# One-core graph layer with a small MLP: bias sums moved, skip tiles in four banks, counts moved, operand 3 in halves, statistics and last stores reordered

### What is the reference?

```python
xn = _layernorm(x)                                   # x: 1250 x 512
q, k, v = ((xn @ W + b).reshape(n, 4, 512) for W, b in ((Wq, bq), (Wk, bk), (Wv, bv)))
alpha = einsum('ehc,ehc->eh', q[dst], k[src]) / sqrt(512)      # 20000 edges, dst sorted
attn = softmax of alpha over the edges of each dst
agg = segment_sum(attn[:, :, None] * v[src], dst).reshape(n, 2048)
x_attn = agg + xn @ Wskip + bskip
h = x_attn @ Wlin + blin + x_attn[:, :512]
x = x + gamma * (h - mean(h)) / sqrt(var(h) + 1e-5) + beta
z = _layernorm(x)
# and / or / xor: nibbles decoded from z[:, 16:80], three two-layer MLPs, one chosen by z[:, 1:4]
x = x + z + one-hots of the two results (times 2 and a mask) in columns 80:112
```

### What does the change do?

- Bias sums: for heads 1 to 3 the 8 matmuls with Wq stay behind block 0 of product 3h and the 8 with Wk go behind block 1. For head 0 both stay behind product 0.
- Skip tiles rotate through four PSUM banks (`ps_r`, `ps_o` and the two of `ps_t`) instead of two; PE waits for the last product's save first.
- Product 1's counts: parts 0, 1, and 2 with 3 go behind blocks 1, 2 and 3; before, parts 0 and 1 went behind block 1.
- Operand 3 (Wlin of head 0) is split into its high and low parts in two halves of its columns, as operand 2 was.
- The squares of both layer norms of the end take the sum with scale -512 in place of the mean, so ACT does them ahead of the mean; their output has a buffer each. POOL divides by 512 cubed.
- The last two row tiles are stored in three parts: columns 112:512 and 0:80 when they are scaled, and columns 80:112 after the result, tile 9 first.

```diff
 G_PROD, M_PROD, K_PROD = range(3)
+SKIP_BANKS = 4
 LAST_G = 3 * (H - 1)
...
         z_low = [put(f"z_low{i}", [P, Z_LOW], F32) for i in range(2)]
-        junk = put("junk", [P, D], BF16)
+        junk = [put(f"junk{i}", [P, D], BF16) for i in range(2)]
         flag_pool = put("flag_pool", [P, 4], F32)
...
         split_ready = [sem(f"split_ready{i}") for i in range(2)]
-        half_hi, half_split = sem("half_hi"), sem("half_split")
+        half_hi, half_split = [sem(f"half_hi{n}") for n in (2, 3)], sem("half_split")
         prod_done, prod_hi, prod_free = sem("prod_done"), sem("prod_hi"), sem("prod_free")
...
-            return ps_r[0:R, 0, :] if t % 2 == 0 else ps_o[0:R, :]
+            return (ps_r[0:R, 0, :], ps_o[0:R, :], ps_t[0:R, 0, :], ps_t[0:R, 1, :])[t % SKIP_BANKS]
...
-            def store(t):
+            def store_rest(t):
                 rows = min(R, N - R * t)
+                sp.wait_ge(o_scaled, t + 1)
+                for a, b in ((LO_HI_OUT + 32, D), (0, LO_HI_OUT)):
+                    sp.dma_start(out[R * t:R * t + rows, a:b], acc[0:rows, t, a:b]).then_inc(out_done, 16)
+
+            def store_result(t):
+                rows = min(R, N - R * t)
+                some = slice(LO_HI_OUT, LO_HI_OUT + 32)
                 if t == BY_POOL:
                     sp.wait_ge(o_pool, 1)
                 else:
-                    sp.wait_ge(o_ready, t + 1 if t < BY_POOL else t)
+                    sp.wait_ge(o_ready, t)
+                sp.dma_start(out[R * t:R * t + rows, some], acc[0:rows, t, some]).then_inc(out_done, 16)
+
+            def store(t):
+                rows = min(R, N - R * t)
+                sp.wait_ge(o_ready, t + 1)
                 sp.dma_start(out[R * t:R * t + rows, :], acc[0:rows, t, :]).then_inc(out_done, 16)
...
                     load_x(NT - 1)
-            for t in range(NT - 4, NT):
+            for t in range(NT - 4, NT - 2):
                 store(t)
-            sp.wait_ge(out_done, 16 * NT)
+            for t in range(NT - 2, NT):
+                store_rest(t)
+            for t in (NT - 1, NT - 2):
+                store_result(t)
+            sp.wait_ge(out_done, 16 * (NT + 4))
...
-                link(nc.gpsimd.tensor_scalar(veps[0:R, t:t + 1], stats[0:R, t, square:square + 1], 1.0 / D, EPS,
+                link(nc.gpsimd.tensor_scalar(veps[0:R, t:t + 1], stats[0:R, t, square:square + 1], 1.0 / D ** 3, EPS,
                                              ALU.mult, ALU.add))
...
                 nc.gpsimd.tensor_scalar(stats[0:R, t, 4:5], rstd[0:R, t:t + 1], 1.0, None, ALU.add)
+                pool.wait_ge(z_mean, t + 1)
                 nc.gpsimd.tensor_scalar(nmr[0:R, t:t + 1], mv[0:R, t, 1:2], rstd[0:R, t:t + 1], -1.0,
...
                     nc.scalar.activation(opnd[n][0][:, k, :], stage[n][:, k, :], ACT.Copy).then_inc(first_hi, 1)
-            split_hi(1, 1)
+            def split_hi_halves(n):
+
+                for half, high in enumerate((half_hi[n - 2], hi_ready[n % 2])):
+                    some = half_cols(half)
+                    nc.scalar.activation(opnd[n][0][:, :, some], raw(n)[:, :, some], ACT.Copy).then_inc(high, 1)
+
+            act.wait_ge(diag_ready, 1)
+            split_hi_halves(3)
             act.wait_ge(early_in[0], 16)
-            nc.scalar.activation(opnd[2][0][:, :, half_cols(0)], raw(2)[:, :, half_cols(0)],
-                                 ACT.Copy).then_inc(half_hi, 1)
-            nc.scalar.activation(opnd[2][0][:, :, half_cols(1)], raw(2)[:, :, half_cols(1)],
-                                 ACT.Copy).then_inc(hi_ready[0], 1)
+            split_hi_halves(2)
             for job in JOBS:
...
                 act.wait_ge(acc_ready, NT * H + t + 1)
+                nc.scalar.activation(junk[0][0:R, :], acc[0:R, t, :], ACT.Square, scale=-float(D), bias=stats[0:R, t, 0:1],
+                                     accum_out=stats[0:R, t, 1:2]).then_inc(h_square, 1)
                 nc.scalar.activation(mv[0:R, t, 0:1], stats[0:R, t, 0:1], ACT.Copy, scale=1.0 / D).then_inc(h_mean, 1)
-                act.wait_ge(h_mean, t + 1)
-                nc.scalar.activation(junk[0:R, :], acc[0:R, t, :], ACT.Square, scale=-1.0, bias=mv[0:R, t, 0:1],
-                                     accum_out=stats[0:R, t, 1:2]).then_inc(h_square, 1)
 
             def z_squares(t):
 
                 act.wait_ge(res_ready, t + 1)
+                nc.scalar.activation(junk[1][0:R, :], acc[0:R, t, :], ACT.Square, scale=-float(D), bias=stats[0:R, t, 2:3],
+                                     accum_out=stats[0:R, t, 3:4]).then_inc(z_square, 1)
                 nc.scalar.activation(mv[0:R, t, 1:2], stats[0:R, t, 2:3], ACT.Copy, scale=1.0 / D).then_inc(z_mean, 1)
-                act.wait_ge(z_mean, t + 1)
-                nc.scalar.activation(junk[0:R, :], acc[0:R, t, :], ACT.Square, scale=-1.0, bias=mv[0:R, t, 1:2],
-                                     accum_out=stats[0:R, t, 3:4]).then_inc(z_square, 1)
...
-            def split_halves():
-
-                for some, high, low in ((half_cols(0), half_hi, half_split), (half_cols(1), hi_ready[0], split_ready[0])):
+            def split_lo_halves(n):
+
+                for half, high in enumerate((half_hi[n - 2], hi_ready[n % 2])):
+                    some = half_cols(half)
                     dve.wait_ge(high, 1)
-                    nc.vector.tensor_tensor(opnd[2][1][:, :, some], raw(2)[:, :, some],
-                                            opnd[2][0][:, :, some].bitcast(F32), ALU.subtract).then_inc(low, 1)
+                    ins = nc.vector.tensor_tensor(opnd[n][1][:, :, some], raw(n)[:, :, some],
+                                                  opnd[n][0][:, :, some].bitcast(F32), ALU.subtract)
+                    if half:
+                        ins.then_inc(split_ready[n % 2], 1)
+                    elif n == 2:
+                        ins.then_inc(half_split, 1)
...
                                     ALU.add).then_inc(bias_parts, 1)
-            split_lo(1, 1)
+            split_lo_halves(3)
             for job in JOBS:
...
                     if i == 0:
-                        split_halves()
+                        split_lo_halves(2)
                     if i == 2:
...
                 dve.wait_ge(z_rstd, t + 1)
+                dve.wait_ge(z_mean, t + 1)
                 nc.vector.tensor_scalar(z[0:R, :], acc[0:R, t, 0:Z_LOW], mv[0:R, t, 1:2], rstd[0:R, t:t + 1],
...
                 ins.then_inc(prod_done, 1)
-                if i == 0 and kind == G_PROD:
-                    uv_parts(h, left, right)
+                if i < 2 and kind == G_PROD:
+                    uv_part(h, i, (left, right)[i])
                 if i == 0 and kind == K_PROD:
                     bias_rows(h, right)
                 if 0 < p <= NT and (p, i) != (1, 0):
-                    for some in ((0, 1) if (p, i) == (1, 1) else (i,)):
+                    for some in {(1, 1): (0,), (1, 2): (1,), (1, 3): (2, 3)}.get((p, i), (i,)):
                         count_part(p - 1, some)
...
                             ins.then_inc(prod_done, 1)
-                uv_parts(0, opnd[0], opnd[1])
+                for a in range(2):
+                    uv_part(0, a, opnd[a])
...
-            def uv_parts(h, wq, wk):
-
-                if h == 0:
+            def uv_part(h, a, w):
+
+                if h == 0 and a == 0:
                     pe.wait_ge(bias_parts, 1)
-                for a, (w, b) in enumerate(((wq, 1), (wk, 0))):
-                    for k in range(KC):
-                        at = 2 * H * (KC * h + k)
-                        for s in range(2):
-                            ins = nc.tensor.matmul(ps_uv[:, a, :], bpad[:, b, at:at + 2 * H], w[s][:, k, :],
-                                                   start=(h == 0 and k == 0 and s == 0),
-                                                   stop=(h == H - 1 and k == KC - 1 and s == 1))
-                if h == H - 1:
+                for k in range(KC):
+                    at = 2 * H * (KC * h + k)
+                    for s in range(2):
+                        ins = nc.tensor.matmul(ps_uv[:, a, :], bpad[:, 1 - a, at:at + 2 * H], w[s][:, k, :],
+                                               start=(h == 0 and k == 0 and s == 0),
+                                               stop=(h == H - 1 and k == KC - 1 and s == 1))
+                if h == H - 1 and a == 1:
                     ins.then_inc(uv_done, 1)
...
             skip_part(1, (2, 3))
+            pe.wait_ge(prod_free, 12 * H)
             pe.wait_ge(total_ready, 1)
...
             for t in range(2, NT):
-                pe.wait_ge(skip_free, t - 1)
+                if t >= SKIP_BANKS:
+                    pe.wait_ge(skip_free, t - SKIP_BANKS + 1)
                 skip_part(t, range(KC))
```

More of the change, by code:

```diff
@@ L750, in split_hi @@
                     if n % 2 == odd:
[L751 to L758, removed]
+                        act.wait_ge(stage_in[odd], 16 * (n // 2 - 1))
```

(1 more changed line is left out.)

### What did one profiled run look like?

The page is one execution under the profiler, slowest core; times in us unless marked ns, Lnnn a source line. Parts: engine busy times, 40 slices in busy tenths (PEclk is TensorE's granted clock), DMA queues, the critical chain, the costliest instruction groups (busy, mean ns, idle before and its releaser), DMA issues.

```text
span 1004.1 us, 13119 instructions
## 1 busy us (share of the span) xinstructions
PE 985.0 (98%) x4841; PEld 804.6 (80%) x4841; DVE 579.6 (58%) x1224; ACT 337.0 (34%) x530; POOL 105.3 (10%) x232
## 2 busy tenths in 40 slices
PE   9999999999999999999999999999999999999994
PEld 6677767588888888888888888888888888888883
DVE  6999987452455455226454542354455325788786
ACT  4447555102223223114222321133232213445353
POOL 2121101000000000000000000000000000344465
PEclk9999999999999999999999999999999999999997
DMA  9856654400152335004323430161334103443421
GB/s 328 301 193 210 246 187 165 169 1 1 52 189 62 97 98 169 28 1 147 121 79 105 154 88 1 27 214 54 105 79 163 52 1 82 154 125 100 143 82 40
DMA packets 43048, 115.82 MB, mean 115 GB/s; under 512 B 4960, under 2 KB 25306, under 8 KB 39660
## 3 DMA queue, kind: packets, MB, share of 16 engines
q1 hardware_dynamic: 38380, 98.20, 31.3%
q0 software_dynamic: 4608, 16.78, 4.3%
HBM read 70.07 MB, written 44.90 MB: 114 GB/s over the span
## 4 chain that ended last, share of the span: by engine, by line
PE 94%; DVE 3%; DMA 1%; issue 1%; ACT 0%; SPq 0%; DVEq 0%
PE ps_o L1513 10%; PE ps_o L1514 10%; PE ps_o L1515 10%; PE ps_r L1513 9%; PE ps_r L1514 9%; PE ps_r L1515 9%; PE ps_s L1514 9%; PE ps_s L1515 9%; PE ps_s L1513 9%; PE ps_t L1513 2%; PE ps_t L1515 2%; PE ps_t L1514 2%; PE ps_s L1632 1%; PE ps_s L1592 1%; DMA early<-in_Wv 1%
## 5 line engine op out<-in xcount | busy, mean ns | idle before, releaser
L1514 PE MATMUL ps_s<-xT_lo,tT 128*128 128x512 f32 (+1 forms) x480 | 168.7, 351 | 0.0
L1515 PE MATMUL ps_s<-xT_hi,tT 128*128 128x512 f32 (+1 forms) x480 | 168.4, 351 | 0.0
L1513 PE MATMUL ps_s<-xT_hi,tT 128*128 128x512 f32 (+1 forms) x480 | 168.1, 350 | 0.0
L1513 PE MATMUL ps_o<-y,pT 128*128 128x512 f32 x380 | 148.6, 391 | 0.0
L1514 PE MATMUL ps_o<-y,pT 128*128 128x512 f32 x380 | 148.0, 389 | 0.0
L1515 PE MATMUL ps_o<-y,pT 128*128 128x512 f32 x380 | 148.0, 389 | 0.0
L881 ACT ACTIVATE prob<-prob,nbias 128x1250 f32<-128x1250 f32 x40 | 53.7, 1342 | 267.8 <-DVE nbias L1277 267.8
L1271 DVE CUSTOM_DVE_ANT_0 prob<-ps_s,maskb 128x1250 f32<-128x1250 f32 x40 | 58.2, 1455 | 128.0 <-issue 127.8
L1513 PEld LDWEIGHTS ps_s<-xT_hi,tT 128*128 128x128 f32 x480 | 90.6, 189 | 14.3 <-issue 0.3
L1514 PEld LDWEIGHTS ps_s<-xT_lo,tT 128*128 128x128 f32 x480 | 90.6, 189 | 13.9
L1515 PEld LDWEIGHTS ps_s<-xT_hi,tT 128*128 128x128 f32 x480 | 90.7, 189 | 12.6
(11 more groups left out here) (289 smaller groups left out, 1761.1 us busy)
## 6 DMA issues: line engine op xcount, KB each, us to landing
regrouped<-prob SPq DMA_DIRECT2D x156, 160.0 KB, 2.8
whole<-regrouped SPq DMA_DIRECT2D x39, 640.0 KB, 3.9
products<-prod_parts POOLq DMA_DIRECT2D x32, 512.0 KB, 3.8
gbuf<-products SPq DMA_DIRECT2D x4, 2048.0 KB, 8.2
mbuf<-products SPq DMA_DIRECT2D x4, 2048.0 KB, 9.1
stage<-in_Wskip SPq DMA_DIRECT2D x4, 1024.0 KB, 5.3
stage<-in_Wq SPq DMA_DIRECT2D x3, 1024.0 KB, 5.2
stage<-in_Wk SPq DMA_DIRECT2D x3, 1024.0 KB, 5.9
```

The lines of the kernel that those rows point to most:

```text
L1513: nc.tensor.matmul(out_, a[0], b[0], start=start, stop=False)
L1514: nc.tensor.matmul(out_, a[0], b[1], start=False, stop=False)
L1515: return nc.tensor.matmul(out_, a[1], b[0], start=False, stop=stop)
```

### How fast was the old version?

| what | value |
|---|---|
| time, median of 3 runs | 1007.43 us (1007.0 to 1008.04) |
| the profiled execution's own time | 1006.13 us |
| its span | 1004.1 us |
| PE busy / weight loads / DVE / ACT / POOL | 985.0 / 804.6 / 579.6 / 337.0 / 105.3 us |
| granted TensorE clock, mean | 0.995 |
| share of the chain that ended last: PE / DVE / DMA / issue | 94% / 3% / 1% / 1% |
| PE's waits by releaser: first matmul of skip tile 2, for DVE's `acc` | 2.5 us, once |
| PE's waits: one-hot tiles (`onehot_dst`) | 1.4 us, twice, longest 1.2 |
| PE's waits: the first MLP transposes and inputs of the end | 6.5 us and 0.8 us |
| last DVE instruction (the result of tile 9) | from 1000.81, 0.19 us |

### Did it help?

The edit hardly moved the run time (-0.42%).

| | before | after |
|---|---|---|
| time, median of 6 runs | 1008.18 us (1007.0 to 1008.7) | 1003.74 us (1002.36 to 1004.65) |
| ratio, 95% interval | | 0.9958 (0.9945 to 0.9970) |
| the profiled execution's own time, and its span | 1006.13, 1004.1 us | 1004.65, 1002.5 us |
| DVE / ACT / POOL busy | 579.6 / 337.0 / 105.3 us | 579.2 / 335.0 / 107.7 us |
| the first matmul of skip tile 2 waits for DVE | 2.47 us | none |

The change is faster by 4.2 us by the ratio (3.0 to 5.5), where 1.3 us was forecast. So the two traces alone do not hold the whole difference.

What follows compares the result with a forecast made beforehand. PE was taken to bound the kernel, busy for 985.0 of 1004.1 us. Front 0, skip tiles about -1.4 us and end about +0.1 us made -1.3 us in all: 1006.1 us, range 1004.9 to 1007.4.

Steps and rivals of the forecast that it cites:

- that step: Skip tiles: four banks remove PE's 2.47 us wait ahead of tile 2; about -1.4 us, kept, since no PE wait follows.
- PE's own register load and branch: Under the wait ahead of skip tile 2: PE's load and branch on the count check, estimated at 1.1 us.
- The front: Bias sums, product 1's counts and operand 3: PE still leaves product 1 at 36.3 us; put at 0.
- The wait of 1.2 us behind block 1 of product 1: PE's 1.22 us wait for one-hot tiles goes there but comes back behind block 3, as DVE's order is unchanged.
- The end: Behind PE's last large matmul: later centring, quicker second norm and smaller last stores sum to about +0.1 us.
- small last stores: At the end of the span: last stores of 32 columns in place of 512, estimated 0.5 us less.
- The centring of the last tile: Tile 9 at the end: centring waits for the mean, now behind the squares, so it starts 0.8 us later.
- the second norm: At the end: its squares no longer wait for the mean's 0.20 us, giving back 0.2 us.
- The alternative that the forecast named: Skip stage gives all 2.47 us, small stores 1 us: about 1004.6 us; chance of faster by over 0.2%: 0.23.

### Why was the prediction wrong?

The main cause of the measured gain is the wait of PE (2.47 us) ahead of tile 2, the third skip tile, which the four banks take away; its price was more than its length. With the skip tiles in four banks and nothing else changed the kernel took 1003.76 us beside 1007.70 us, ratio 0.9962 (0.9949 to 0.9975): 3.8 us (2.5 to 5.1), which is within the intervals the whole gain (4.2 us measured first, 3.4 us the second time). The forecast gave that step 1.4 us. Two things were wrong in it.

- **The estimate that PE's own register load and branch lie under the wait and keep 1.1 us of it failed.** It was taken from DVE, whose sequencer needs 0.55 us for the load and which stood 1.55 us around load and branch. On PE the last matmul of tile 1 and the first of tile 2 start 0.23 us apart after the change, like any two others: load and branch cost nothing there, and the skip tiles are 2.64 us shorter in the trace. The value that both load had long been there (written by 192.5 us, loaded on DVE only after 197.8 us in the trace after). The difference on record is that DVE's load comes directly behind a wait for DVE's own last result, while PE still had matmuls to run; that this is the reason is argued, not tested. A rule on it is in the Trainium skill, "Advanced Engine Details and Errata", section "Sequencer and Instruction Queues": while a control instruction executes, other engine instructions can be read and queued. The 0.23 us agree with that.
- **A term was missing: what standing still does to the clock behind it.** In two of four traces that have the full wait of 2.5 us, the granted clock was 0.50, which is 1.2 GHz, for about 3 us of the tile behind it, and that tile took 4.33 and 4.24 us in place of 2.85, up to 1.48 us more. The trace from which the forecast was made showed 1.00 there, and its execution (1006.13 us) was faster than all six timed runs of the same kernel. Nine matmuls of no use put into the wait, with tile 2 held back as before, made the kernel 1.6 us faster (ratio 0.9984, 0.9975 to 0.9994), and in its trace granted clock 1.00 stood behind it. From the first skip matmul to tile 2 it took 12.08 us with them as without, so what they give back is the clock's. The Trainium skill, "TensorE: Matmul & The Clock Gate", section "What's actually happening", says that a gate halves the clock by how busy TensorE has lately been, and that its watch does not start with the kernel. That agrees with a fall in two of four traces after the same idle time.

By the traces without a fall the step is 2.7 us: 2.64 us up to tile 2 and 0.1 us in it. What is left of the 3.8 us, 1.1 us on the average of the executions, is put down to the clock; the filled wait puts the clock at 1.6 us (0.6 to 2.5), which holds 1.1. Two falls of 1.4 to 1.5 us in four traces would average 0.7 us; four traces are too few to fix the share. The spans of the timed runs point to more. Both traces with the fall have a span above 1005.0 us and both without it one below, and 32 of 46 timed runs of the kernel before lie at 1005.0 us or above, against 1 of 12 with the wait filled. By that the fall stands in some 0.7 of the executions, and 0.7 of 1.48 us is 1.0 us; this is an estimate, since other delays move the span too. With four banks and one wait put back, so that tile 2 waited for tile 0 again, the kernel took 1006.63 us beside 1007.57 us, so 0.7 us (-0.3 to 1.6) of the gain stayed; that is not resolved.

The rest of the forecast held:

- **The front (bias sums, counts of product 1, operand 3 in halves) is worth 0.** The wait of 1.2 us behind block 1 of product 1 was to come back behind block 3, because DVE makes the last one-hots no earlier. It did: 1.8 us in one wait there, and the kernel with these parts alone took 1007.86 us beside 1007.70 us, ratio 0.9999 (0.9990 to 1.0008). Behind that wait two of the three traces with the new order have a fall of the granted clock to 0.50 too, at 36 to 40 us, and two of the five with the old order have one at 30 to 34 us. In the new order it did not last: with the front alone the first skip matmul began at 187.12 us, beside 187.06 before.
- **The end (squares ahead of the means, small last stores) is worth +0.1 us.** The centring of the last tile, which needs the mean, started 0.7 us later (0.8 forecast), the second norm gave back 0.3 us (0.2), the small last stores 0.3 us (0.5 estimated): +0.1 us in the two traces, and 1007.54 us beside 1007.70 us with these parts alone, ratio 1.0001 (0.9992 to 1.0010).

The alternative that the forecast named, all 2.47 us of the wait gone and 1 us from the stores, came to 1004.6 us: its first half was right (2.6 us), its second was not (0.3 us), and some 1.1 us of clock took the place.

### What carries over to other kernels?

On an engine that is busy for 98% of the time, price a wait of TensorE by its length and by the half clock that can follow it: here a wait of 2.5 us cost 3.8 us on average (2.5 to 5.1), half of its length again. One trace shows one execution of that; compare its own time with the timed runs, and if it lies at their edge, look at the granted clock behind every wait in a second trace before trusting the sum. A register load and a branch on TensorE need not cost what they cost on an engine that has just run out of work.

### What did the runs show of the hardware?

- Behind an idle time of 2.5 us of PE the granted clock fell in two traces of four, and it did not fall during it: in the kernel with only the changes of the end the matmuls ran at full clock for about 1.2 us after the wait (200.01 to 201.2 us), then at half for about 3 us, though PE was busy again all that time. With only the changes of the front it was the same (199.20 to 200.4 us, then about 3 us).
- Waits of 1.2 and 1.8 us for one-hots were followed by such falls too (granted clock 0.94 or 0.95 from 30 to 60 us in four of the eight traces). The whole change was traced twice, with a wait of 1.74 and of 1.80 us there: the second has the fall, the first has not.
- One load of 1 MB (Wk of head 1), issued at 34 us into a stretch where the DMA engines were full (share 1.00 to 1.03 from 34 to 42 us), began to be used between 42.3 and 43.5 us in seven executions and at 45.1 us in one. PE lost 1.8 us behind it there, and was 1.4 us later than before at the first skip tile.
